# The normalised x on VectorE, K's low parts on GpSimd's queue, and another order of the last three groups, in a fused attention-and-scan kernel

## The chip, the cores and the metric

The kernel runs on the 8 cores of one Trainium2 chip; each core takes one image of the batch and no core talks to another. The metric is device time in microseconds (us) of the slowest core. Before the change it is 139.37 us, the median of 3 runs (139.09 to 139.74).

## The reference

x has the shape (8, 64, 128, 32): batch, rows, columns, channels. In the reference's own lines, shortened:

```python
q = _conv_same(X, Wq, bq); k = _conv_same(X, Wk, bk); v = _conv_same(X, Wv, bv)   # 3x3, dilation 2
scores = jnp.einsum('bhqf,bhkf->bhqk', q, k)          # one 128 x 128 matrix for each image row
attn = jax.nn.softmax(scores, axis=-1)
...
g = jax.nn.relu(conv_col(xcol + h) + b)               # _L1_conv_ref: a scan over the 128 columns, last first
...
x = x + _L0_conv_ref(_gn(x), ...)                     # _gn: each channel normalised over its image
x = x + _L1_conv_ref(_gn(x), ...)
```

The first half is attention along each image row on the normalised x. The second half normalises the sum again and runs a recurrence over 128 columns, each step of which needs the step before it.

## The kernel before, in words

Every core works in three stages. **Start:** it loads x, takes the statistics of the first normalisation and makes the scale and shift (`sc1`, `bi1`). **Attention** runs over 8 groups of 8 image rows (`NG` = 8, g from 0 to 7). **Scan:** after the statistics of the second normalisation, 128 dependent steps on TensorE and VectorE.

fp32 accuracy is kept by splitting operands into a float16 high part and a low part (the remainder), so that a product becomes two or three matmuls. One group goes through these steps:

- `normalise`: ScalarE writes `xn` = sc1 x raw + bi1 in fp32 (line 447; two halves with their own shifts for the first and the last group, lines 456 and 457). `xn` has two buffers.
- `hi` (ScalarE) makes the float16 part `xh`, `lo` (VectorE, line 759) the remainder `xl`.
- `conv_qk` and `conv_v` (TensorE, lines 950 and 918) multiply xh and xl with the high and low weights `wh` and `wlo`, which `split_weights` makes (VectorE, lines 744 and 748).
- `evac_qk` (ScalarE) writes `kk` (float16) and `qk` (fp32) from PSUM; `copy_hi` (VectorE, line 794) copies kk to `qq`; `lo_qk` (GpSimd, line 354) makes the remainder `qkl`. `move` (SyncE's queue) issues six DMAs that bring the parts of q and k to the partitions where the matmuls want them: two each for kk (line 273), the low parts of q (line 276) and the low parts of k, `kl` (line 278).
- `scores` (line 975) gives the row maxima (`row_max`, VectorE, line 807); `shifted_scores` computes the scores again, transposed, into the two banks of `ps_t`: kk times qq, kl times qq, and minus the maximum (lines 1009, 1015, 1020; in group 7 lines 994, 999, 1002).
- Two exponentials on ScalarE read both banks of ps_t: `pt` in fp32 and `ph` in float16 (lines 523 and 524). `lo_exp` makes the remainder `pl` (VectorE, line 813; for parts of groups 5 and 6 GpSimd, line 381).
- `evac_v` (ScalarE) and `lo_v` (VectorE, line 781) split v into `vh` and `vl`. `values` (line 918, ps_o) multiplies; `normed` divides by the row sums (VectorE, lines 773 and 775), `to_rows` transposes (line 1051), `residual` adds to x in `xo` (line 767) and `stats2` takes statistics (line 787).

After group 7, `first_parts` sums up the statistics of the groups so far, `last_parts` adds those of the last one (line 631), one matmul gathers them over the partitions, and a chain of small VectorE instructions gives the scale of the second normalisation.

The order is written out by hand: each engine's block lists its calls, `step(g)` is called for each group, and semaphores tie the engines together. Every engine runs its list strictly in order. A group's work is spread over several steps: in step g TensorE runs the scores of g, the q/k convolution of g + 2, the v convolution of g + 1 and the values of g - 1. A shifted score must not start before the exponentials of the group before it have read ps_t; the semaphores are `exp_done` and, in group 7, `shifted_first`, `shifted` and `exp_first`, since there the two banks are handled one after the other. `pl_pool` counts GpSimd's pieces of pl, `pl_done` VectorE's.

## Time and profile before

| | before |
|---|---|
| median of 3 runs (lowest to highest) | 139.37 us (139.09 to 139.74) |
| the profiled execution's own time | 139.35 us |
| its span on the slowest core, core 2 (all cores) | 137.5 us (136.0 to 137.5) |
| busy share of the span | TensorE 87%, VectorE 72%, ScalarE 65%, GpSimd 27% |
| granted TensorE clock, mean of core 2 | 0.724 |

The span runs from a core's first to its last instruction; the time of the execution is 1.85 us longer. All times below are of core 2 unless another core is named, in us from the start of the span. In a timeline the first number is the start and the second the duration; instructions overlap a little at their ends, so that the next one on an engine may start before the last one's duration is over. A bracket at the end of a row gives the idle time of the engine before the instruction and what ended it.

### The profile page before, as it was taken

How to read it: one execution, taken by the hardware profiler on the slowest of the kernel's cores; microseconds unless marked ns; L12 is line 12 of the kernel's file. 1: busy time of each engine (PE TensorE's matmuls, PEld its weight loads, DVE VectorE, ACT ScalarE, POOL GpSimd, SP SyncE). 2: the span in 40 equal slices, each digit the busy share in tenths (PEclk: the TensorE clock that was granted, in tenths of full speed). 3: DMA queues.
4: the chain of work that ended last, by engine and by line, in shares of the span. 5: the costliest groups of instructions: out<-in, count | busy, mean ns of one | idle time of the engine just before them, and what ended most of it. 6: DMA issues, size and time to landing. Idle time of an engine off the chain costs nothing.

```text
span 137.5 us, 4569 instructions; the slowest of 8 cores (136.0 to 137.5 us)
## 1 busy us (share of the span) xinstructions
PE 119.2 (87%) x1850; PEld 84.2 (61%) x1850; DVE 99.6 (72%) x406; ACT 89.8 (65%) x167; POOL 36.6 (27%) x70
## 2 busy tenths in 40 slices
PE   4996898999999999765168989999999999999980
PEld 1342445485775867654166668687777868777660
DVE  6769744868998898948675667777777776777762
ACT  4008798899997956682089979796967859332000
POOL 6912234208611315410042031313112221300200
PEclk9999999999999999995555555555555555555555
DMA  4999201111111111000000001010101010010101
GB/s 138 177 295 355 77 27 43 50 43 55 38 48 33 48 43 49 16 0 5 0 0 2 5 0 44 0 39 5 39 5 39 7 42 0 5 39 5 39 0 39
DMA packets 5640, 6.51 MB, mean 47 GB/s; under 512 B 1138, under 2 KB 4084, under 8 KB 5620
## 3 DMA queue, kind: packets, MB, share of 16 engines
q1 hardware_dynamic: 5620, 6.23, 15.5%
q8 instruction: 14, 0.23, 0.8%
q14 instruction: 6, 0.05, 0.1%
HBM read 3.57 MB, written 1.08 MB: 34 GB/s over the span
## 4 chain that ended last, share of the span: by engine, by line
PE 60%; DVE 12%; ACT 10%; issue 6%; DMA 4%; SPq 3%; POOL 2%; ACTq 0%; POOLq 0%; DVEq 0%
PE ps_t L1160 7%; PE ps_s L1160 7%; PE ps_s L930 6%; PE ps_qk L950 5%; PE ps_v L1160 4%; PE ps_o L1160 4%; DMA kl<-qkl 4%; PE ps_qk L1160 4%; PE ps_x L1160 3%; PE ps_v L918 2%; PE ps_s L1113 2%; PE ps_t L1113 2%; PE ps_o L918 2%; POOL qkl L354 2%; ACT ph L524 2%
## 5 line engine op out<-in xcount | busy, mean ns | idle before, releaser
L354 POOL TENSOR_TENSOR qkl<-qk,qq 128x512 f16<-128x512 f32 x8 | 9.3, 1159 | 24.7 <-ACT qk L477 16.6
L930 PE MATMUL ps_s<-xl 128*128 128x512 f16 x34 | 10.2, 463 | 2.1 <-DVE xl L666 2.1
L573 ACT ACTIVATE res<-xo,wtb 64x128 f32<-64x128 f32 x16 | 8.2, 510 | 5.6 <-POOL og L411 5.5
L807 DVE TENSOR_REDUCE nmax<-ps_s 128x8 bf16<-128x1024 f32 x8 | 9.7, 1213 | 0.9 <-PE ps_s L975 0.9
L543 ACT ACTIVATE xlh<-xo,affine 64x128 f16<-64x128 f32 x15 | 9.1, 606 | 1.4 <-DVE affine L662 1.1
L490 ACT ACTIVATE gst<-gst,eps 128x1 f32<-128x1 f32 x2 | 0.6, 294 | 13.4 <-DVE gst L638 13.4
L523 ACT ACTIVATE pt<-ps_t,s_scale 128x1024 f32<-128x1024 f32 x7 | 7.9, 1125 | 1.8 <-PE ps_t L1020 1.7
L813 DVE TENSOR_TENSOR pl<-pt,ph 128x1024 f16<-128x1024 f32 (+1 forms) x8 | 8.7, 1092 | 0.4 <-ACT ph L524 0.3
L411 POOL TENSOR_TENSOR og<-og,res 128x264 f32<-128x264 f32 x7 | 5.2, 739 | 13.0 <-ACT og L584 12.9
L543 ACT ACTIVATE xl<-xo,affine 64x128 f32<-64x128 f32 x14 | 8.4, 600 | 0.2
L759 DVE TENSOR_TENSOR xl<-xn,xh 128x512 f16<-128x512 f32 x8 | 6.4, 794 | 2.8 <-ACT xh L466 2.8
L930 PEld LDWEIGHTS ps_s<-xl 128*128 128x128 f16 x34 | 3.9, 120 | 7.1 <-issue 3.2
L918 PE MATMUL ps_v<-wh,xh 128*128 128x64 f16 x96 | 8.1, 193 | 0.1
L918 PE MATMUL ps_v<-wh,xl 128*128 128x64 f16 x96 | 8.0, 193 | 0.0
L918 PE MATMUL ps_v<-wlo,xh 128*128 128x64 f16 x96 | 8.0, 193 | 0.0
L476 ACT ACTIVATE kk<-ps_qk,bqk,scales 128x512 f16<-128x512 f32 x7 | 5.5, 783 | 3.7 <-PE ps_qk L950 3.3
L524 ACT ACTIVATE ph<-ps_t,s_scale 128x1024 f16<-128x1024 f32 x7 | 7.9, 1124 | 0.0
L401 POOL TENSOR_TENSOR xrl<-xr,xrh 128x128 f16<-128x128 f32 x7 | 2.9, 420 | 17.8 <-ACT xr L543 17.8
L404 POOL TENSOR_TENSOR xll<-xl,xlh 128x136 f16<-128x136 f32 x7 | 3.1, 442 | 14.4 <-ACT xl L543 14.4
L950 PE MATMUL ps_qk<-xl,wh 128*128 128x512 f16 x21 | 5.7, 379 | 0.6 <-DVE xl L759 0.6
L950 PE MATMUL ps_qk<-xh,wh 128*128 128x512 f16 x21 | 5.7, 380 | 0.6 <-ACT xh L454 0.6
L918 PE MATMUL ps_o<-vh,ph 128*128 128x33 f16 x64 | 5.8, 180 | 0.0
(283 smaller groups left out, 432.0 us busy)
## 6 DMA issues: line engine op xcount, KB each, us to landing
raw<-x_taps SPq DMA_DIRECT2D x8, 256.0 KB, 7.4
out<-og SPq DMA_DIRECT2D x8, 132.0 KB, 1.8
xo<-x_rows SPq DMA_DIRECT2D x3, 256.0 KB, 2.9
kk<-kk SPq DMA_DIRECT2D x16, 32.0 KB, 1.9
qq<-qkl SPq DMA_DIRECT2D x16, 32.0 KB, 1.9
kl<-qkl SPq DMA_DIRECT2D x16, 32.0 KB, 1.9
wtb<-w_conv SPq DMA_DIRECT2D x1, 289.0 KB, 6.3
xo<-x_rows SPq DMA_DIRECT2D x2, 128.0 KB, 5.5
```

Of the source, the lines that this page charges most:

```text
L354: nc.gpsimd.tensor_tensor(qkl[s][:], qk[s % 2][:], qq[s][:], ALU.subtract).then_inc(qkl_done, 1)
L523: nc.scalar.activation(pt[s2][:], ps_t[:], ACT.Exp, scale=s_scale[:])
L524: nc.scalar.activation(ph[s2][:], ps_t[:], ACT.Exp, scale=s_scale[:]).then_inc(exp_done, 1)
L543: return nc.scalar.activation(to, columns(frm, chunk, odd), ACT.Identity, bias=bi2[frm, 0:1], scale=sc2[frm, 0:1])
L573: nc.scalar.activation(late[to, :, t0:t0 + COLS], columns(frm, chunk, 1), ACT.Identity, bias=bv[frm])
L759: nc.vector.tensor_tensor(xl[s][:, :, DIL:DIL + W], xn[:, s % 2], xh[s][:, :, DIL:DIL + W], ALU.subtract).then_inc(lo_done, 1)
L807: nc.vector.tensor_reduce(nmax[s][:], ps_s[:], AX_X, ALU.max, negate=True).then_inc(max_done, 1)
L813: nc.vector.tensor_tensor(pl[s][:, halves], pt[s][:, halves], ph[s][:, halves], ALU.subtract).then_inc(pl_done, 1)
L918: last = nc.tensor.matmul(out_ap, lhsT, rhs, start=(n == 0), stop=(n == len(pairs) - 1))
L930: nc.tensor.matmul(ps_s[:, 0].rearrange("p t w -> p (t w)"), xl[3][:, 0, 0:P], xl[3][:, :, 0:W], start=True, stop=True)
L950: last = nc.tensor.matmul(conv_bank(g), w_[:, d, for_qk], x_[s][:, :, DIL * d:DIL * d + W], start=(w_ is wh and x_ is xh and d == 0), stop ...
L1160: mm = nc.tensor.matmul(acc(n), w_[:, d, :], state[:, d:d + width], start=False, stop=last and d == 1, skip_group_check=True)
```

## The change

- The fp32 `normalise` of groups 2 to 7 goes from ScalarE to VectorE, as one instruction for each group (two for group 7). On ScalarE it stood before `hi`; on VectorE it stands behind `lo` and `copy_hi` of earlier groups.
- VectorE's start of the attention has another order: `lo(0)` now stands ahead of the split of v's weights.
- The two DMAs of kl of groups 0, 1 and 7 (`BY_POOL`) are issued by GpSimd, right behind its `lo_qk` of that group, and no longer by SyncE.
- The shifted scores of group 6 go to the bank of `ps_qk` and the first bank of ps_t, those of group 7 to the second bank of ps_t and to ps_qk (`shifted_bank`). The exponentials of groups 5, 6 and 7 are made bank by bank, and `exp_half` tells of the first one. The shifted scores of group 7 stand ahead of `conv_v` of group 7.
- `pl`: GpSimd makes the first half of group 5 and all of groups 6 and 7, in halves; VectorE the second half of group 5.
- At the end `first_parts` sums over six groups and `last_parts` adds two; the division, the transposes (into ps_x and ps_s) and the residual of group 7 are done in two halves.

The core of the diff:

```diff
+BY_POOL = (0, 1, NG - 1)
...
+        parts = [sb("parts0", [P, R, 15]), sb("parts1", [P, R, 15])]
...
+        def shifted_bank(g, j):
+            last_qk = ps_qk[:].rearrange("p (t w) -> p t w", w=W)
+            if g == NG - 2:
+                return (last_qk, ps_t[:, 0])[j]
+            if g == NG - 1:
+                return (ps_t[:, 1], last_qk)[j]
+            return ps_t[:, j]
...
+                if g in BY_POOL:
+                    return
...
+                if g in BY_POOL:
+                    pool.wait_ge(qkl_done, g + 1)
+                    for j in range(2):
+                        pool.dma_start(kl[s][2 * C * j:2 * C * j + C],
+                                       qkl[s][2 * C * j + C:2 * C * (j + 1)]).then_inc(kl_by_pool[BY_POOL.index(g)], 16)
...
-            def lo_exp(g, s, halves):
-                pool.wait_ge(exp_done, g + 1)
+            def lo_exp(g, s, j):
+                if j == 0:
+                    pool.wait_ge(exp_half, g - (NG - 4))
+                else:
+                    pool.wait_ge(exp_done, g + 1)
                 pool.wait_ge(pv_mm, g - 1)
-                nc.gpsimd.tensor_tensor(pl[s][:, halves], pt[s][:, halves], ph[s][:, halves], ALU.subtract).then_inc(pl_pool, 1)
+                nc.gpsimd.tensor_tensor(pl[s][:, j], pt[s][:, j], ph[s][:, j], ALU.subtract).then_inc(pl_pool, 1)
...
-            lo_exp(NG - 3, 1, slice(1, 2))
-            lo_exp(NG - 2, 0, slice(0, 2))
+            lo_exp(NG - 3, 1, 0)
+            lo_exp(NG - 2, 0, 0)
+            lo_exp(NG - 2, 0, 1)
+            lo_exp(NG - 1, 1, 0)
+            lo_exp(NG - 1, 1, 1)
...
             hi(1, 1)
             act.wait_ge(qk_factors, 1)
             evac_qk(0, 0)
-            normalise(2, 2, 0)
             hi(2, 2)
             evac_v(0, 0)
             evac_qk(1, 1)
-            normalise(3, 3, 0)
             act.wait_ge(qk_scales, 1)
             def step(g, s, quarter):
@@ -518,23 +535,20 @@
                     hi(3, 3)
                     evac_v(1, 1)
-                if g < NG - 1:
-                    act.wait_ge(shifted, g + 1)
+                act.wait_ge(shifted, g + 1)
+                if g < NG - 3:
                     nc.scalar.activation(pt[s2][:], ps_t[:], ACT.Exp, scale=s_scale[:])
                     nc.scalar.activation(ph[s2][:], ps_t[:], ACT.Exp, scale=s_scale[:]).then_inc(exp_done, 1)
                 else:
-                    for j, (ready, full, done) in enumerate(((shifted_first, 1, exp_first), (shifted, NG, exp_done))):
-                        act.wait_ge(ready, full)
-                        nc.scalar.activation(pt[s2][:, j], ps_t[:, j], ACT.Exp, scale=s_scale[:])
-                        nc.scalar.activation(ph[s2][:, j], ps_t[:, j], ACT.Exp, scale=s_scale[:]).then_inc(done, 1)
-                if g == 0:
-                    normalise(4, 0, 1)
+                    for j, done in enumerate((exp_half, exp_done)):
+                        nc.scalar.activation(pt[s2][:, j], shifted_bank(g, j), ACT.Exp, scale=s_scale[:])
+                        nc.scalar.activation(ph[s2][:, j], shifted_bank(g, j), ACT.Exp, scale=s_scale[:]).then_inc(done, 1)
                 if exists(g + 4):
                     hi(g + 4, s)
-                if exists(g + 5):
-                    normalise(g + 5, (s + 5) % 4, quarter + (s + 5) // 4)
-                if g and exists(g + 1):
+                if g and g < NG - 2:
                     evac_v(g + 1, 1 - s2)
+                if g == NG - 1:
+                    evac_v(g, 1)
...
-            split_weights(for_v, 2)
...
+            def normalise(g):
+
+                dve.wait_ge(raw_in[g], 16)
+                dve.wait_ge(lo_done, g - 1)
...
+
+            lo(0, 0)
+            split_weights(for_v, 2)
+            lo(1, 1)
+            normalise(2)
             dve.wait_ge(ident_ok, 1)
             nc.vector.tensor_copy(identb[:], ident[:]).then_inc(identb_ok, 1)
-            lo(0, 0)
-            lo(1, 1)
             copy_hi(0, 0)
+            normalise(3)
             lo(2, 2)
...
                     copy_hi(2, 2)
+                    normalise(4)
                     lo(3, 3)
                     return
                 if exists(g + 3):
                     lo(g + 3, (s + 3) % 4)
                 if exists(g + 2):
                     copy_hi(g + 2, (s + 2) % 4)
+                if exists(g + 4):
+                    normalise(g + 4)
...
             row_max(NG - 2, 0)
             normed(NG - 4, 0)
-            lo_exp(NG - 3, 1, slice(0, 1))
+            lo_exp(NG - 3, 1, slice(1, 2))
+            row_max(NG - 1, 1)
             lo_v(NG - 2, 0)
-            row_max(NG - 1, 1)
             residual(NG - 4, 0)
             stats2(NG - 4)
             normed(NG - 3, 1)
-            lo_v(NG - 1, 1)
             residual(NG - 3, 1)
             stats2(NG - 3)
-            lo_exp(NG - 1, 1, slice(0, 1), exp_first)
             normed(NG - 2, 0)
-            lo_exp(NG - 1, 1, slice(1, 2))
+            lo_v(NG - 1, 1)
+            dve.wait_ge(bn2, NG - 2)
+            first_parts(1, bst[:, 0:NG - 2, :])
             residual(NG - 2, 0)
-            normed(NG - 1, 1)
+            dve.wait_ge(pv_mm, NG)
+            nc.vector.reciprocal(rs[1][:], ps_ov[:, :, C]).then_inc(recip, 1)
+            dve.wait_ge(recip, NG)
+            for t, done in enumerate((norm_first, norm_done)):
+                rows = slice(R * t, R * t + R)
+                nc.vector.tensor_tensor(on[1][:, rows], ps_ov[:, rows, 0:C], rs[1][:, rows].unsqueeze(2).to_broadcast([P, R, C]),
+                                        ALU.mult).then_inc(done, 1)
             stats2(NG - 2)
-            dve.wait_ge(bn2, NG - 1)
-            first_parts(1, bst[:, 0:NG - 1, :])
-            residual(NG - 1, 1)
+            for t, (ready, full, frm) in enumerate(((t_first, 1, ps_x[:, 0:W]), (t_mm, NG, ps_s[:, 0, 0, :]))):
+                dve.wait_ge(ready, full)
+                cols = xo[:, (2 * NG - 2 + t) * W:(2 * NG - 1 + t) * W]
+                last = nc.vector.scalar_tensor_tensor(cols, frm, unscale_v[:], cols, ALU.mult, ALU.add)
+                last.then_inc(resid if t else resid_first, 1)
+            dve.wait_ge(resid_first, 1)
             stats2(NG - 1)
             dve.wait_ge(bn2, NG)
-            last_parts(1, bst[:, NG - 1:NG, :])
+            last_parts(1, bst[:, NG - 2:NG, :])
...
                 pe.wait_ge(ql_moved[s], quarter * 32 + 32)
-                if not isinstance(g, int) or g >= 1:
+                if g == NG - 2:
+                    pe.wait_ge(exp_half, 1)
+                    pe.wait_ge(qk_done, NG)
+                elif g == NG - 1:
+                    pe.wait_ge(exp_done, NG - 2)
+                    pe.wait_ge(exp_half, 2)
+                elif g >= 1:
...
+                    pe.wait_ge(pl_pool, 1)
                 pe.wait_ge(v_done, g + 1)
                 if not isinstance(g, int) or g >= 1:
                     pe.wait_ge(norm_done, g)
                 for j in range(2):
-                    if g == NG - 1:
-                        pe.wait_ge(pl_done, NG - 1 + j)
+                    if g >= NG - 2:
+                        pe.wait_ge(pl_pool, 2 * (g - (NG - 2)) + 2 + j)
...
             scores(NG - 1, (NG - 1) % 4, (NG - 1) // 4)
             to_rows(NG - 4, 0)
             values(NG - 3, 1)
+            shifted_scores(NG - 1, (NG - 1) % 4, (NG - 1) // 4)
             conv_v(NG - 1, (NG - 1) % 4)
-            shifted_scores(NG - 1, (NG - 1) % 4, (NG - 1) // 4)
             to_rows(NG - 3, 1)
             values(NG - 2, 0)
             to_rows(NG - 2, 0)
             values(NG - 1, 1)
-            to_rows(NG - 1, 1)
+            pe.wait_ge(resid, NG - 1)
+            for t, (ready, full, to, done) in enumerate(((norm_first, 1, ps_x[:, 0:W], t_first),
+                                                         (norm_done, NG, ps_s[:, 0, 0, :], t_mm))):
+                pe.wait_ge(ready, full)
+                nc.tensor.transpose(to, on[1][:, R * t:R * t + R, :].rearrange("p r f -> p (r f)"), ident[:]).then_inc(done, 1)
```

**VectorE, the start of the attention.** In these rows wh and wlo of 3x64 are the split of v's weights, xl is `lo` of groups 0 to 2, qq `copy_hi` of group 0, and xn<-raw the new instruction. Before:

```order
L717 TENSOR_SCALAR bqk<-wtb,scales,factor 128x1
L744 TENSOR_SCALAR wh<-wtb,w_scale 128x3x64
L748 SCALAR_TENSOR_TENSOR wlo<-wtb,w_scale,wh 128x3x64
L797 CAST identb<-ident 128x128
L759 TENSOR_TENSOR xl<-xn,xh 128x4x128 x2
L794 COPY qq<-kk 128x512
L759 TENSOR_TENSOR xl<-xn,xh 128x4x128
```

With the change:

```order
L731 TENSOR_SCALAR bqk<-wtb,scales,factor 128x1
L771 TENSOR_TENSOR xl<-xn,xh 128x4x128
L758 TENSOR_SCALAR wh<-wtb,w_scale 128x3x64
L762 SCALAR_TENSOR_TENSOR wlo<-wtb,w_scale,wh 128x3x64
L771 TENSOR_TENSOR xl<-xn,xh 128x4x128
L813 TENSOR_SCALAR xn<-raw,affine 128x512
L825 CAST identb<-ident 128x128
L806 COPY qq<-kk 128x512
L813 TENSOR_SCALAR xn<-raw,affine 128x512
L771 TENSOR_TENSOR xl<-xn,xh 128x4x128
```

The first xl moved ahead of the two weight instructions, and two xn came in, one behind the second xl and one ahead of the third.

**GpSimd, from the lo_qk of group 4 to the end of the attention**, with the semaphores that each waits for. Before:

```order
L354 TENSOR_TENSOR qkl<-qk,qq 128x512 [waits qk_done,qq_done,scan_w_ok]
L354 TENSOR_TENSOR qkl<-qk,qq 128x512 [waits qk_done,qq_done] x3
L381 TENSOR_TENSOR pl<-pt,ph 128x512 [waits pv_mm,exp_done]
L381 TENSOR_TENSOR pl<-pt,ph 128x1024 [waits pv_mm,exp_done]
L417 TENSOR_SCALAR xr<-xo,affine 128x128 [waits gn2_ok,edges_ok,scan_w_ok]
```

With the change:

```order
L368 TENSOR_TENSOR qkl<-qk,qq 128x512 [waits qk_done,qq_done,scan_w_ok]
L368 TENSOR_TENSOR qkl<-qk,qq 128x512 [waits qk_done,qq_done] x3
L372 DMA kl<-qkl 32x512 [waits qkl_done]
L372 DMA kl<-qkl 32x512
L403 TENSOR_TENSOR pl<-pt,ph 128x512 [waits pv_mm,exp_half] x2
L403 TENSOR_TENSOR pl<-pt,ph 128x512 [waits pv_mm,exp_done]
L403 TENSOR_TENSOR pl<-pt,ph 128x512 [waits pv_mm,exp_half]
L403 TENSOR_TENSOR pl<-pt,ph 128x512 [waits pv_mm,exp_done]
L442 TENSOR_SCALAR xr<-xo,affine 128x128 [waits gn2_ok,edges_ok,scan_w_ok]
```

Two DMA issues now stand between the last lo_qk and the first pl, and there are five halves of pl where there were three. Two such pairs of issues stand at the start as well, behind the first and behind the second lo_qk.

**VectorE, the end of the attention**, from the residual of group 5 on (before) and from that of group 5 on (with the change). Before:

```order
L767 SCALAR_TENSOR_TENSOR xo<-ps_x,unscale_v,xo 128x256 [waits t_mm]
L787 BN_STATS bst<-xo 128x6 [waits resid]
L813 TENSOR_TENSOR pl<-pt,ph 128x512 [waits exp_first]
L773 RECIPROCAL rs<-ps_o 128x8 [waits pv_mm]
L775 TENSOR_TENSOR on<-ps_o,rs 128x256 [waits recip]
L813 TENSOR_TENSOR pl<-pt,ph 128x512 [waits exp_done]
L767 SCALAR_TENSOR_TENSOR xo<-ps_x,unscale_v,xo 128x256 [waits t_mm]
L773 RECIPROCAL rs<-ps_o 128x8 [waits pv_mm]
L775 TENSOR_TENSOR on<-ps_o,rs 128x256 [waits recip]
L787 BN_STATS bst<-xo 128x6 [waits resid]
L621 BN_AGGR first<-bst 128x2 [waits bn2]
L623 TENSOR_SCALAR parts<-own,first 128x4 [waits chain]
```

With the change:

```order
L785 RECIPROCAL rs<-ps_o 128x8 [waits pv_mm]
L787 TENSOR_TENSOR on<-ps_o,rs 128x256 [waits recip]
L793 SCALAR_TENSOR_TENSOR vl<-ps_v,vh 128x8x32 [waits vh_done]
L635 BN_AGGR first<-bst 128x2 [waits bn2]
L637 TENSOR_SCALAR parts<-own,first 128x4 [waits chain]
L638 TENSOR_SCALAR parts<-own,first 128x4
L639 TENSOR_SCALAR parts<-own 128x4
L779 SCALAR_TENSOR_TENSOR xo<-ps_x,unscale_v,xo 128x256 [waits t_mm]
L888 RECIPROCAL rs<-ps_o 128x8 [waits pv_mm]
L892 TENSOR_TENSOR on<-ps_o,rs 128x128 [waits recip]
L892 TENSOR_TENSOR on<-ps_o,rs 128x128
L799 BN_STATS bst<-xo 128x6 [waits resid]
```

The two pl are gone, and the sum over the earlier groups (first, parts) moved ahead of the division of the last group (the second rs).

## Rows read from the trace of the kernel before

**Rows 1.** Windows: stretch, its length, busy us of five engines, clock, DMA, GB/s.

```profile
13.60:25.18 11.58, 10.13 (x132) 5.67 (x133) 6.78 (x14) 9.74 (x17) 4.40 (x6) 1.00 0.16 52
25.18:47.14 21.96, 21.82 (x410) 15.38 (x411) 19.07 (x33) 20.93 (x30) 7.94 (x9) 1.00 0.17 45
47.14:66.75 19.61, 14.53 (x287) 11.01 (x284) 16.23 (x36) 11.24 (x16) 4.44 (x3) 0.87 0.09 22
69.69:134.30 64.61, 61.41 (x983) 47.20 (x983) 44.72 (x257) 42.73 (x98) 12.56 (x25) 0.50 0.05 17
```

**Rows 2.** The first line of the page.

```profile
span 137.5 us, 4569 instructions; the slowest of 8 cores (136.0 to 137.5 us)
```

**Rows 3.** Timeline of TensorE: start, duration, line, operation, idle before.

```profile
15.71 0.82 PE L950 MATMUL ps_qk<-xl,wh 128*128 128x512 f16 x3 [0.64 <-DVE xl L759]
...
23.96 0.40 PE L1015 MATMUL ps_t<-qq,kl 32*128 32x128 f16 x8 [0.52 <-DMA kl<-qkl]
...
30.48 0.40 PE L975 MATMUL ps_s<-kk,qq 32*128 32x128 f16 x8
...
41.69 0.40 PE L975 MATMUL ps_s<-kk,qq 32*128 32x128 f16 x8
...
47.14 0.40 PE L975 MATMUL ps_s<-kk,qq 32*128 32x128 f16 x8
...
53.38 0.40 PE L1009 MATMUL ps_t<-qq,kk 64*128 64x128 f16 x8 [0.28 <-ACT ph L524]
...
58.14 0.39 PE L999 MATMUL ps_t<-qq,kl 32*128 32x128 f16 x4 [0.79 <-DMA kl<-qkl]
```

**Rows 4.** Timeline of TensorE on core 3, the same instruction as the last.

```profile
57.17 0.39 PE L999 MATMUL ps_t<-qq,kl 32*128 32x128 f16 x4
```

**Rows 5.** Timeline of VectorE.

```profile
12.88 0.48 DVE L744 TENSOR_SCALAR wh<-wtb,w_scale 128x384 f16<-128x384 f32 x1
...
14.11 0.34 DVE L744 TENSOR_SCALAR wh<-wtb,w_scale 128x192 f16<-128x192 f32 x1
...
14.96 0.68 DVE L759 TENSOR_TENSOR xl<-xn,xh 128x512 f16<-128x512 f32 x1
...
41.80 0.21 DVE L773 RECIPROCAL rs<-ps_o 128x8 f32<-128x8 f32 x1 [0.39 <-PE ps_o L918]
...
53.72 1.29 DVE L813 TENSOR_TENSOR pl<-pt,ph 128x512 f16<-128x512 f32 x1
...
60.97 0.67 DVE L813 TENSOR_TENSOR pl<-pt,ph 128x512 f16<-128x512 f32 x1
...
63.69 0.21 DVE L773 RECIPROCAL rs<-ps_o 128x8 f32<-128x8 f32 x1 [0.20 <-PE ps_o L918]
...
66.41 0.18 DVE L631 TENSOR_TENSOR parts<-own,bst 128x24 f32<-128x24 f32 x1
```

**Rows 6.** Timeline of ScalarE.

```profile
13.87 0.58 ACT L457 ACTIVATE xn<-raw,affine 128x256 f32<-128x256 f32 x1
...
25.96 1.11 ACT L524 ACTIVATE ph<-ps_t,s_scale 128x1024 f16<-128x1024 f32 x1
...
58.96 0.69 ACT L528 ACTIVATE pt<-ps_t,s_scale 128x512 f32<-128x512 f32 x1 [1.54 <-PE ps_t L1002]
```

**Rows 7.** Groups by line: count, busy us, mean ns, idle before.

```profile
L447 ACT ACTIVATE xn<-raw,affine 128x512 f32<-128x512 f32 x6 | 4.8, 807 | 0.0
```

**Rows 8.** The tile kl: durations in ns (min/median/max), and landing times.

```profile
L278 SPq DMA_DIRECT2D kl<-qkl x16: 590/591/1406, 20.6 to 54.2; - x16
...
DMA to landing us min/median/max: 1.8/1.9/3.9
```

**Rows 9.** Timeline of GpSimd.

```profile
18.22 1.16 POOL L354 TENSOR_TENSOR qkl<-qk,qq 128x512 f16<-128x512 f32 x1 [3.61 <-ACT qk L477]
...
51.21 1.16 POOL L354 TENSOR_TENSOR qkl<-qk,qq 128x512 f16<-128x512 f32 x1 [4.11 <-ACT qk L477]
53.31 1.15 POOL L381 TENSOR_TENSOR pl<-pt,ph 128x512 f16<-128x512 f32 x1 [0.94 <-ACT ph L524]
```

More of the change, by code:

```diff
@@ L807, in row_max, with lo_exp @@
                 nc.vector.tensor_reduce(nmax[s][:], ps_s[:], AX_X, ALU.max, negate=True).then_inc(max_done, 1)
-            def lo_exp(g, s, halves=slice(0, 2), ready=exp_done):
-                dve.wait_ge(ready, g + 1 if ready is exp_done else 1)
+            def lo_exp(g, s, halves=slice(0, 2)):
+                dve.wait_ge(exp_done, g + 1)
                 nc.vector.tensor_tensor(pl[s][:, halves], pt[s][:, halves], ph[s][:, halves], ALU.subtract).then_inc(pl_done, 1)
```

78 lines of the change are left out of this document (32 added, 46 removed).

## The prediction

> **What bounds the kernel now.** I read the windows first [rows 1]. The scan, from 69.69 on, is 64.61 us of the 137.5; none of its instructions moves, and TensorE runs it at 0.50 of its clock throughout. The change can win or lose only before it, in three stretches. From 13.60 to 25.18 no engine is full (TensorE 10.1 of 11.6, ScalarE 9.7): chains of waits set the pace. From 25.18 to 47.14 TensorE is busy 21.8 of 22.0 and ScalarE 20.9. From 47.14 to 66.75 nothing is full again (TensorE 14.5 and VectorE 16.2 of 19.6): a tail in which three groups drain one after the other.
>
> Then the timeline of TensorE [rows 3], since its brackets say what each stretch waits for. In the first stretch it waits 0.64 for the low part of x of group 0 and 0.52 for kl of group 0. From 30.48 the scores of groups 2 to 5 follow each other; between the last two lie 5.45 (41.69 to 47.14), TensorE's own work for one group. In the tail it waits for ScalarE's ph at 53.38, because the shifted scores of group 6 need both banks of ps_t read, and for kl of group 7 at 58.14. This last landing was unlucky on core 2: core 3 is there at 57.17 [rows 4].
>
> All sums are made against the profiled execution, 139.35, beside a median of 139.37, so nothing has to be shifted between them.
>
> **Start of the attention.** xn of group 0 is ready at 14.45 (13.87 + 0.58 [rows 6]), but its low part starts at 14.96 [rows 5], behind the two instructions for v's weights. With lo(0) ahead of them it starts at 14.50: 0.46 gained, down to the kk and qk of group 0. The weight split then ends near 15.9, just when the v convolution wants it. ScalarE loses two xn here, of 0.81 each by their group [rows 7]; this puts xh of group 2 more than a microsecond earlier and removes a further small wait on TensorE, 0.14 by my count. VectorE makes xn of groups 2 and 3 while it waits for ScalarE.
>
> kl of group 0: GpSimd's lo_qk, now at 18.22 for 1.16 [rows 9], moves 0.47 forward and ends at 18.9. GpSimd then issues two DMAs itself. The trace has no DMA issue of GpSimd; call its length D. Bounds: 0 below, if GpSimd only hands the order on; above, 1.41, the longest of SyncE's 16 issues of kl [rows 8]. The nearest row is SyncE's median, 0.59, for the same transfer. GpSimd needs 1.7 times as long as VectorE for the same subtraction (1.15 against 0.67 [rows 5, 9]), so I take D = 1.0, 1.7 times 0.59. The second issue starts at 18.95 + D, and the data is there 1.9 [rows 8] plus D - 0.59 later: 20.26 + 2D = 22.3. TensorE, 0.60 earlier than now, wants it at 22.8. The wait of 0.52 is gone, and the matmuls of kl start 0.52 + 0.60 = 1.12 earlier, as do the first exponentials (ph ends at 25.96 + 1.11 = 27.07 now, near 25.95 then). SyncE has two issues fewer in front of kk of group 1, which therefore isn't late either.
>
> The Trainium skill, page "DMA: Bandwidth & Descriptors", section "Latency and other measured facts", puts the first byte at about 0.6 us for a hardware-generated DMA and about 1 us for GpSimd's: with that as D the sum stays as it is.
>
> From the end of ph to the scores of group 2 the chain is lo_exp, lo_v, conv_v, values: 30.48 - 27.07 = 3.41, all of it unchanged. So the scores of group 2 come 1.1 earlier. Behind them ScalarE, without its xn, no longer holds back the next step, worth 0.2 more. **Start: 1.3 gained.**
>
> kl of group 1 is the tighter case. lo_qk of group 1 waits for GpSimd's first pair of issues; the second pair lands at 21.46 + 4D = 25.5, wanted at 26.4. lo_qk of group 2 then runs from 20.2 + 4D = 24.2 to 25.4, and VectorE's lo_exp of group 0 follows at 25.95. Both fit at D = 1.0; from D = 1.2 on each 0.1 more costs 0.4.
>
> **Middle.** Price of an xn on VectorE: the nearest rows are its two weight instructions of the same kind, 0.48 for 384 columns and 0.34 for 192 [rows 5], that is 0.73 ns a column and 0.57 for 512. Bounds: ScalarE's 0.81 [rows 7] above, and 0.34, the 192-column row, below. About 0.1 of it overlaps its neighbours, so 0.47 is added to VectorE in each of three steps. VectorE waits 0.39 for TensorE at the end of a step (at 41.80 [rows 5]); that is the cover. The remaining 0.08 a step reaches TensorE only when VectorE's lo_v is late for the v convolution, and no instruction of TensorE from 36 to 47 carries a wait, so I count nothing. TensorE stays the bound at 5.45; ScalarE's freed time is idle time. With 0.81 instead it would be 0.3 a step, 0.9 at most in all.
>
> Here VectorE and GpSimd meet. The row shows it: pl of 128x512 takes VectorE 0.67 alone, but 1.29 when it starts at 53.72, inside GpSimd's own pl that runs from 53.31 to 54.46 [rows 5, 9]; it ends one bare duration after GpSimd. So whoever starts second waits. An xn stands right behind copy_hi, which is also what starts GpSimd's lo_qk; it begins before the copy's semaphore reaches GpSimd, so GpSimd waits, not VectorE, and qkl has more than a step of time.
>
> The Trainium skill, page "SBUF — State Buffer", section "Who interferes with whom", says that a VectorE copy or tensor_scalar in a two-port mode locks GpSimd out for the whole instruction, and section "SBUF: two separate sides" that this also holds up the descriptors of a DMA issued from GpSimd. By that rule the copy and the xn of the first steps (0.3 and 0.5) fall into GpSimd's second pair and kl of group 1 lands at 26.3, 0.1 ahead of need: the sum stays, and the margin of that landing shrinks from 0.9 to 0.1.
>
> **Tail.** Times from the scores of group 5, 47.14 now [rows 3], called 0. Before, last_parts stands at 66.41 [rows 5], that is 19.27.
> - Shifted scores of group 6 start at 5.8 (banks free) instead of 6.24 and end at 7.0; exponentials in halves of 0.6 (start to start, a little under the 0.69 of [rows 6]) from 7.2: first bank free at 8.45, all at 9.6.
> - GpSimd: lo_qk of group 7 ends at 5.23 (51.21 + 1.16 [rows 9]); two issues, 2.0; first half of pl of group 5 at 7.3, 1.15, done 8.45. Values of group 5 on TensorE 8.5 to 9.1: about half a microsecond later than before, TensorE idles ahead of them.
> - Shifted scores of group 7 at 9.2 (bank free 8.45, kl landed by 8.8) to 10.4. Before they ended at 12.9: the largest gain, 2.5.
> - Exponentials of group 7 from 10.6, four of 0.6, to 13.0; GpSimd's last half of pl 13.1 to 14.3 (VectorE did it in 0.67, so 0.5 is given back); values done 14.85; VectorE's division 15.1.
> - From the last division to last_parts: 66.41 - 63.69 = 2.72 now [rows 5], of which 0.72 (first_parts) moves ahead, so 2.0; the halves gain 0.1 at most, left out. last_parts at 17.1.
>
> 19.27 - 17.1 = 2.2. Of that 0.2 goes for twelve statistics in place of six. **Tail: 2.0 gained**, if TensorE's clock does not fall earlier than now; the windows give 0.87 for the tail, so it already falls inside it [rows 1], and I count nothing for it.
>
> Sum: 1.3 + 2.0 = 3.3. From it I take 0.5: part of the tail's gain is core 2's late landing, 58.14 against 57.17, while the slowest of 8 cores will again be one with some bad luck (136.0 to 137.5 now [rows 2]). 139.35 - 3.3 + 0.5 = 136.55.
>
> **Rivals.**
> 1. GpSimd's issues take longer than a microsecond, by themselves or by VectorE's locks. At D = 1.4 the start loses 0.8 and the tail 0.8 (two issues stand ahead of pl of group 5): 136.55 + 1.6 = 138.15. For: no row shows an issue of GpSimd, SyncE's go up to 1.41, and the 1.29 shows that the two engines hold each other up. Against: half of SyncE's 16 are at 0.59 or below.
> 2. Slower than before: the same mechanism at D = 2.0. kl of group 1 lands at 29.5, three microseconds late; lo_qk of group 2 falls on lo_exp; the tail's two issues cost 2.0 more. 3.3 - 4 x 0.8 - 2.0 = -1.9: 141.3. It turns from gain to loss at about D = 1.7.
> 3. VectorE becomes the bound in the middle: lo_qk gets ahead of xn, which then waits up to 1.0. VectorE's step would be 5.45 - 0.39 + 0.47 + 1.0 = 6.53, 1.1 too long, in the three steps of groups 5 to 7. 136.55 + 3.2 = 139.75. For: the 1.29 row. Against: the order of copy, xn and semaphore.
> 4. D as short as SyncE's 0.6: the tail is 0.8 better, and with no bad luck 139.35 - 4.1 = 135.25.
>
> **Chances.** Forecast, with rival 4 as its lower end: 0.60, own range 135.1 to 137.6. Rival 1: 0.19. Rival 3: 0.09. Rival 2: 0.12. The range of 8 in 10 reaches from 135.1 over rival 1 to 138.8. A measurement of this kernel can tell a change from none from about 0.5% on, 0.7 us. Faster than 138.67: the forecast's 0.60 and 0.16 of rival 1, 0.76. Within 0.5%: the rest of rival 1, 0.03, 0.06 of rival 3 and 0.03 of rival 2 near its break-even, 0.12. Slower: what is left of rivals 2 and 3, 0.12.
>
> **What will show it.** Right: low part of x of group 0 at 14.5; no wait for kl of groups 0 and 1; scores of group 2 near 29.3 and of group 5 near 45.8, 5.45 between them; TensorE idle about 0.9 ahead of the values of group 5; last_parts 17 after the scores of group 5; the scan as long as now. Wrong: GpSimd's issues well over 1 us, TensorE waiting for kl of group 1, lo_exp or xn on VectorE near twice their length, or steps longer than 5.45.

## The result: 138.15 us, and the profile after

The changed kernel took 138.15 us in the median (138.00 to 138.26), the kernel before, run beside it, 139.26: a ratio of 0.9914 (95% interval 0.9887 to 0.9941), 0.9% faster. The forecast was 136.55: right in sign, but 2.8 us of gain were forecast and 1.1 measured.

The profiled execution took 138.26. The first line of its page, and the windows of [rows 1] on its slowest core, core 0:

```profile
span 136.3 us, 4580 instructions; the slowest of 8 cores (135.1 to 136.3 us)
```

```profile
13.60:25.18 11.58, 9.45 (x124) 5.25 (x125) 8.14 (x18) 7.87 (x14) 5.77 (x10) 1.00 0.22 68
25.18:47.14 21.96, 21.11 (x374) 14.47 (x373) 20.71 (x34) 18.51 (x26) 8.55 (x9) 1.00 0.14 38
47.14:66.75 19.61, 15.55 (x339) 12.05 (x334) 17.10 (x41) 12.33 (x21) 9.17 (x9) 0.97 0.09 23
```

In the first stretch TensorE is busy 0.7 less than before; in the second VectorE 20.71 and TensorE no longer 21.8. Where TensorE waits now its timeline says, on core 0 (compare [rows 3]):

```profile
15.71 0.82 PE L989 MATMUL ps_qk<-xl,wh 128*128 128x512 f16 x3 [0.24 <-DVE xl L771]
...
22.36 0.39 PE L1014 MATMUL ps_s<-kk,qq 32*128 32x128 f16 x8 [1.48 <-DMA kk<-kk]
...
31.34 0.40 PE L1014 MATMUL ps_s<-kk,qq 32*128 32x128 f16 x8
...
36.79 0.40 PE L1014 MATMUL ps_s<-kk,qq 32*128 32x128 f16 x8
...
42.24 0.40 PE L1014 MATMUL ps_s<-kk,qq 32*128 32x128 f16 x8
...
46.74 0.26 PE L957 MATMUL ps_v<-wh,xh 128*128 128x64 f16 x3 [0.63 <-DVE vl L793]
...
48.49 0.40 PE L1014 MATMUL ps_s<-kk,qq 32*128 32x128 f16 x8
...
56.87 0.19 PE L957 MATMUL ps_o<-vh,ph 128*128 128x33 f16 x1 [0.52 <-DVE pl L840]
```

Two things stand there that were not forecast: 1.48 us for the moved k of group 0 ahead of the first scores (0.92 to 1.48 on the eight cores; none had such a wait before), and a step of 6.25 (42.24 to 48.49) among steps of 5.45 (31.34, 36.79, 42.24), on every core.

The slowest core is one of eight, and core 2 before and core 0 after had different luck. So the table takes the mean of all eight cores of a profiled execution, each stretch read from every core's timeline; three experiments that come below stand beside it.

| stretch, mean of 8 cores, us | before | after | e3 | e7 | e9 |
|---|---|---|---|---|---|
| to ScalarE's first xh of group 0 | 12.45 | 12.69 | 12.37 | 12.48 | 12.34 |
| from there to the scores of group 0 | 8.53 | 9.26 | 9.34 | 8.02 | 8.02 |
| scores of group 0 to those of group 3 | 15.36 | 14.42 | 14.42 | 14.56 | 14.57 |
| scores of group 3 to those of group 5 | 10.90 | 11.70 | 10.91 | 10.90 | 10.91 |
| scores of group 5 to last_parts | 18.44 | 16.87 | 16.94 | 16.91 | 16.88 |
| last_parts to the end of the span | 70.77 | 70.56 | 70.46 | 70.45 | 70.29 |
| span | 136.45 | 135.50 | 134.44 | 133.32 | 133.01 |

After against before: the start gains 0.21 (0.73 lost up to the scores of group 0, 0.94 gained behind them), the middle loses 0.80, the tail gains 1.57. The first and the last row, which the change does not touch, differ by 0.24 and 0.21 between the two executions. On core 2, the slowest before, that last stretch had been 19.27, with the wait of 0.79 for kl of group 7 [rows 3]; it is 16.86 to 16.88 on all cores now, so the slowest core gained 2.4 there.

**The wait at the start.** kk of group 0 is brought over by two DMAs of 32 KB. SyncE issues the first at 17.80 (17.75 before, on core 2); the second lands 3.9 us after its issue in place of the usual 1.9. The rows are SyncE's timeline; two lines of the DMA view of core 0 from 19.0 to 20.2 (queue, packets, MB, share of 16 engines; then issues, KB and us to landing); and three of the page, on instructions, on the instruction queue (a DMA queue that fetches program code) and on kk:

```profile
17.80 1.22 SPq L285 DMA_DIRECT2D kk<-kk  x2
```

```profile
q8 instruction: 1, 0.02, 7.8%
...
kk<-kk SPq DMA_DIRECT2D x1, 32.0 KB, 3.9
```

```profile
PE 118.3 (87%) x1850; PEld 83.2 (61%) x1850; DVE 102.7 (75%) x413; ACT 86.2 (63%) x164; POOL 43.0 (32%) x79
...
q8 instruction: 14, 0.23, 0.7%
...
kk<-kk SPq DMA_DIRECT2D x16, 32.0 KB, 1.9
```

One packet of the instruction queue, 0.23 MB / 14 = 16 KB, keeps one of the 16 DMA engines busy for 7.8% of 16 x 1.2 us = 1.5 us. It starts in the 0.05 us from 19.75 on, among the packets of the second DMA of kk; the starts of packets below are read to 0.05 us. 14 such packets stand against TensorE's 3700 instructions, one to 264; no other engine has so many, so I take them for TensorE's code; e1 and e7 below, which move them by adding instructions to TensorE alone, bear it out. The Trainium skill, page "Runtime: NRT & Kernel Launch", section "Instruction fetch mechanics", says that each sequencer fetches its instructions itself, by a DMA queue of its own, in blocks of 16 KiB or 256 instructions, and that crossing a block is mostly hidden. The sizes agree. Here the cost is not hidden from the kernel's own small transfer: the second DMA of kk, under way with the packet, is 2.0 us late.

**The long step.** The timelines of VectorE and GpSimd, for xn of group 6 and lo_qk of group 4, and for xn of group 7, in two halves, and lo_qk of group 5:

```profile
35.81 0.53 DVE L813 TENSOR_SCALAR xn<-raw,affine 128x512 f32<-128x512 f32 x1
...
41.08 0.41 DVE L816 TENSOR_SCALAR xn<-raw,affine 128x256 f32<-128x256 f32 x1
41.40 1.26 DVE L817 TENSOR_SCALAR xn<-raw,affine 128x256 f32<-128x256 f32 x1
...
36.03 1.33 POOL L368 TENSOR_TENSOR qkl<-qk,qq 128x512 f16<-128x512 f32 x1 [0.29 <-DVE qq L806]
41.25 1.26 POOL L368 TENSOR_TENSOR qkl<-qk,qq 128x512 f16<-128x512 f32 x1 [3.88 <-DVE qq L806]
```

The xn of group 6 starts before lo_qk, as argued, and lo_qk is the longer one. Of group 7 the first half starts before lo_qk too, but the second comes after it and ends just behind it: 0.85 lost. The Trainium skill, page "SBUF — State Buffer", section "Who interferes with whom", has it that of a VectorE instruction in a two-port mode and one of GpSimd whoever issues first holds the shared ports for its whole instruction, and the other waits. The trace agrees for xn, and it goes by single instructions, not by the two halves together.

### The profile page after: what moved, and what is told of

Read it like the earlier page. It is cut to its first block, busy times and chain, and to the rows that moved or that the text cites. A ratio compares the mean times of both kernels' runs of the same rounds, so it can differ in the third digit from the quotient of the medians.

```text
span 136.3 us, 4580 instructions; the slowest of 8 cores (135.1 to 136.3 us)
## 1 busy us (share of the span) xinstructions
PE 118.3 (87%) x1850; PEld 83.2 (61%) x1850; DVE 102.7 (75%) x413; ACT 86.2 (63%) x164; POOL 43.0 (32%) x79
## 4 chain that ended last, share of the span: by engine, by line
PE 55%; DVE 27%; ACT 8%; issue 6%; DMA 2%; SPq 0%; DVEq 0%; ACTq 0%
PE ps_t L1198 7%; PE ps_s L1198 7%; PE ps_s L969 6%; DVE pl L840 5%; PE ps_v L1198 4%; PE ps_o L1198 4%; PE ps_qk L1198 4%; PE ps_x L1198 4%; PE ps_v L957 3%; DVE nmax L834 3%; DVE xl L771 2%; DMA kk<-kk 2%; PE ps_o L957 2%; PE ps_s L1151 2%; PE ps_t L1151 2%
## 5 line engine op out<-in xcount | busy, mean ns | idle before, releaser
L368 POOL TENSOR_TENSOR qkl<-qk,qq 128x512 f16<-128x512 f32 x8 | 9.8, 1219 | 22.2 <-DVE qq L806 13.3
L426 POOL TENSOR_TENSOR xrl<-xr,xrh 128x128 f16<-128x128 f32 x7 | 2.9, 420 | 17.8 <-ACT xr L557 17.8
L840 DVE TENSOR_TENSOR pl<-pt,ph 128x1024 f16<-128x1024 f32 (+1 forms) x6 | 7.8, 1305 | 0.0
L771 DVE TENSOR_TENSOR xl<-xn,xh 128x512 f16<-128x512 f32 x8 | 6.9, 857 | 1.2 <-ACT xh L485 0.8
L403 POOL TENSOR_TENSOR pl<-pt,ph 128x512 f16<-128x512 f32 x5 | 5.8, 1161 | 1.7 <-ACT ph L545 1.7
L957 PEld LDWEIGHTS ps_v<-wh,xh 128*128 128x128 f16 x96 | 5.1, 98 | 1.9 <-DVE vl L793 1.2
```

The source lines that it names most:

```text
L368: nc.gpsimd.tensor_tensor(qkl[s][:], qk[s % 2][:], qq[s][:], ALU.subtract).then_inc(qkl_done, 1)
L403: nc.gpsimd.tensor_tensor(pl[s][:, j], pt[s][:, j], ph[s][:, j], ALU.subtract).then_inc(pl_pool, 1)
L771: nc.vector.tensor_tensor(xl[s][:, :, DIL:DIL + W], xn[:, s % 2], xh[s][:, :, DIL:DIL + W], ALU.subtract).then_inc(lo_done, 1)
L840: nc.vector.tensor_tensor(pl[s][:, halves], pt[s][:, halves], ph[s][:, halves], ALU.subtract).then_inc(pl_done, 1)
L957: last = nc.tensor.matmul(out_ap, lhsT, rhs, start=(n == 0), stop=(n == len(pairs) - 1))
```

## Experiments

Each kernel starts from the changed one unless it says otherwise. Times go by ratios to the kernel before, which ran beside them at medians of 139.78 (e1 to e4), 139.39 (e5 to e8) and 139.44 (e9 to e12).

### e1 to e4: the code packet, GpSimd's issues, the order of xn and copy

e1 splits warm-up matmuls, so that TensorE's code is 32 instructions further on:

```
-            keep_warm(WARM[0])
+            keep_warm(WARM[0], split=16)   # 16 of 25 as two matmuls of 256 columns
```

> The changed kernel, with 16 of TensorE's 25 first warm-up matmuls split into two of half the width: the same columns, 32 more instructions ahead of everything else on TensorE. Theory A: the wait of 0.92 to 1.48 us that all cores of the changed kernel show for the moved k of group 0, ahead of the first scores, comes from a packet of 16 KB on the instruction queue (one, at 19.75 on core 0, over 1 us of one DMA engine) that falls on the second half of that move; with 32 instructions more the packet goes out about 2 us earlier, when nothing is in flight. It expects that packet near 17.5, no wait for kk ahead of the scores of group 0, these 0.9 to 1.4 earlier (near 20.9), and a time of 137.0 to 137.5 instead of 138.15. Rival B: the move is late because GpSimd's two new transfers of kl of group 0 go out while it is under way. It expects the wait unchanged (0.9 to 1.5) and 138.15.

137.96 (ratio 0.9872, 0.9831 to 0.9912). The packet left at 16.6 to 17.4, before the move was issued; no core waits for kk; the scores of group 0 come 1.24 earlier from ScalarE's first xh (8.02 after 9.26). Theory A holds there. Of the 1.24 only 0.6 us reached the time by the ratios (0.2 by the medians), and the interval overlaps with the changed kernel's, so the time by itself settles nothing. The next packet had moved too: in the tail, on four of the eight cores last_parts came 0.7 to 2.2 later than the 16.87 of the changed kernel. TensorE's timeline on cores 0 and 3, and the window 55 to 60 of cores 0, 3 and 4:

```profile
55.91 0.23 PE L1044 MATMUL ps_t<-qq,kk 64*128 64x128 f16 x1 [0.59 <-DMA qq<-qkl]
...
56.00 0.23 PE L1044 MATMUL ps_t<-qq,kk 64*128 64x128 f16 x1 [0.61 <-DMA qq<-qkl]
```

```profile
55.00:60.00 5.00, 4.41 (x81) 4.00 (x78) 2.32 (x6) 2.95 (x6) 2.84 (x3) 0.66 0.00 0
...
55.00:60.00 5.00, 3.57 (x102) 3.14 (x98) 3.69 (x10) 3.55 (x7) 3.44 (x4) 1.00 0.02 4
...
55.00:60.00 5.00, 3.84 (x99) 3.23 (x95) 4.15 (x12) 3.99 (x8) 3.90 (x4) 1.00 0.01 3
```

Core 0 waited 0.59, its granted clock was 0.66 in the mean of that window, and last_parts came at 19.04; core 4 waited 0.15, kept 1.00 and had 17.10. Of the 1.9 us between them only 0.44 is the longer wait; the rest was lost at a lower clock. But the length of the wait does not decide the clock: core 3 waited 0.61, kept 1.00 and had 17.55. So the expectation of e7 below reads these cores wrongly where it ties 0.66 to every wait of 0.59 and more. What lowered the clock on two of the eight cores stays open.

e2 takes GpSimd's issues away:

```
-BY_POOL = (0, 1, NG - 1)
+BY_POOL = ()
```

> The changed kernel, with every kl moved by SyncE as before: GpSimd issues no transfer. Rival B (GpSimd's new transfers hold up the move of kk of group 0): the wait ahead of the first scores is gone, these are at 20.9 and not 22. Theory A (a packet of the instruction queue holds it up): the packet stays at 19.75 and so does a wait of 0.9 to 1.5 ahead of the scores of group 0; in addition kl of group 0 is issued behind the moved q, near 21.3, and kk of group 1 behind that, so the scores of group 1 come 0.5 to 1.0 later than in the changed kernel, and kl of group 7 later in the tail. Time by A 138.8 to 139.8, by B 137.3 to 138.2.

140.76 (1.0093, 1.0058 to 1.0128). The wait for kk is there on all cores (1.03 to 1.57): rival B falls. Of what A expected besides, the later scores of group 1 did not come (scores 0 to 3 unchanged), and the tail was worse: it loses 1.85 in the mean, since kl of group 7 is back behind SyncE's other issues, here on core 0:

```profile
58.60 0.23 PE L1049 MATMUL ps_t<-qq,kl 32*128 32x128 f16 x1 [1.50 <-DMA kl<-qkl]
```

On the five cores that kept a granted clock of 1.00 from 55 to 60 the tail is 1.1 to 1.4 longer; on the other three, at 0.77 to 0.87, it is 2.5 to 3.1. So GpSimd's issues earn their gain in the tail, and nothing at the start as long as kk is late there.

e3 makes xn ahead of the copy, which releases lo_qk:

```
-                if exists(g + 2):
-                    copy_hi(g + 2, (s + 2) % 4)
                 if exists(g + 4):
                     normalise(g + 4)
+                if exists(g + 2):
+                    copy_hi(g + 2, (s + 2) % 4)
```

> The changed kernel, with VectorE's normalised x of group g+4 made ahead of the copy of the k of group g+2 in steps 1 to 3, so that GpSimd's low part, which waits for that copy, cannot start while the normalised x is being made. Theory C: the second half of the normalised x of group 7 took 1.26 us instead of 0.41 because GpSimd's low part of group 5 ran at the same time, and the step from the scores of group 4 to those of group 5 took 6.25 us instead of 5.45 for it, on all cores. It expects that half at 0.41, this step at 5.45, and 137.35 (138.15 less 0.8). Rival D: that step is longer because VectorE's work of it is longer in any order (two instructions in place of one, 0.2 more) and GpSimd's low part then falls on another instruction of VectorE: the step stays at 5.9 to 6.3 and the time at 137.8 to 138.2.

137.17 (0.9818, 0.9782 to 0.9855, clear of the changed kernel's 0.9887 to 0.9941). Theory C holds in both its numbers, the half at 0.41 and the step at 5.45 (the table's 10.91 for two); D falls. VectorE and GpSimd on core 0:

```profile
40.44 0.41 DVE L816 TENSOR_SCALAR xn<-raw,affine 128x256 f32<-128x256 f32 x1
40.76 0.41 DVE L817 TENSOR_SCALAR xn<-raw,affine 128x256 f32<-128x256 f32 x1
41.08 0.29 DVE L806 COPY qq<-kk 128x512 f16<-128x512 f16 x1
...
41.45 1.16 POOL L368 TENSOR_TENSOR qkl<-qk,qq 128x512 f16<-128x512 f32 x1 [4.25 <-DVE qq L806]
```

e4 has the edits of e1 and e3.

> Both edits together: the 32 more instructions ahead on TensorE and the normalised x ahead of the copy. If A and C are both right and lie one behind the other on the path (the start and step 4), the gains add: 1.0 and 0.8, 136.35. If what is gained at the start is given back by the step that follows (VectorE's step of 5.45 from the scores of group 2 on is what it is), the time is that of the normalised x alone, 137.35.

137.63 (0.9843, 0.9794 to 0.9891), not 136.35. Start and middle gained both (scores of group 5 at 45.90 in the mean, 48.07 after), and the tail gave 0.8 of it back as in e1: core 7, with a wait of 1.01 for the moved q of group 7 and a granted clock of 0.66, had last_parts at 19.42; cores 2, 3 and 6, with waits of 0.60 to 0.67, kept 1.00 and had 17.5 to 17.8.

### e5 to e8: what sets the time of the packet

e5 is the kernel before, with `keep_warm(WARM[0], split=4)`: 8 instructions more.

> The kernel before, with 4 of TensorE's 25 first warm-up matmuls split into two of half the width: 8 more instructions ahead, nothing else. In the kernel before the packet of the instruction queue was at 20.5 (cores 0, 1 and 2) and fell on the moves of the low parts of group 0; in the changed kernel it is at 19.7. Theory A: 8 instructions earlier on TensorE it is at 19.4 to 19.9 and falls on the moved k of group 0, as in the changed kernel: TensorE waits 0.8 to 1.5 for kk ahead of the scores of group 0, which come near 22 and not 21, and the waits of 0.5 to 0.9 for kl of group 0 go; scores of group 2 0.2 to 0.6 later, time 139.4 to 140.0 against 139.3. So the loss at the start of the changed kernel would have nothing to do with what the change says. Rival: the wait for kk belongs to the changed order or to GpSimd's issues; scores of group 0 unchanged near 21.

139.68 (1.0013, 0.9983 to 1.0043), and the packet did not move: 20.0 to 20.8. Theory A in this form, a packet placed by the count of TensorE's instructions alone, missed.

e6 gives xn back to ScalarE:

```
+            normalise(2, 2)      # ScalarE; likewise 3, 4, and g + 5 in each step
             hi(2, 2)
...
-            normalise(2)         # VectorE; likewise 3, 4, and g + 4 in each step
```

> The changed kernel, with the normalised x of groups 2 to 7 made by ScalarE where the kernel before makes it; order, banks and GpSimd's issues as changed. Theory C: the step from the scores of group 4 to those of group 5 is 5.45 again (no VectorE instruction of the normalised x is there to be held up), a gain of 0.8; the other steps stay at 5.45 if what VectorE saves (0.55 each) lies beside TensorE's 5.3 to 5.45 of work per step, and ScalarE at 18.5 plus 4 times 0.8 of 22 us holds out; the step from group 2 to group 3 goes from 5.45 to 5.7, as in the kernel before. Time 137.4 to 138.0. Rival E: VectorE's 0.55 are what the middle needs and ScalarE bounds it: the steps go to 5.6 to 5.8 each and the time to 138.3 to 139.

136.71 (0.9813, 0.9773 to 0.9852), better than C and E both expected, and clear of the changed kernel. The step of C is 5.45 again; the surprise was the start. TensorE on core 0:

```profile
20.68 0.40 PE L1022 MATMUL ps_s<-kk,qq 32*128 32x128 f16 x8
...
23.28 0.40 PE L1051 MATMUL ps_t<-qq,kk 64*128 64x128 f16 x8 [0.40 <-DMA qq<-qkl]
```

No wait for kk, though TensorE's program is that of the changed kernel, instruction for instruction; in its place six cores wait 0.35 to 0.50 for the moved low part of q. What the packet does follow is ScalarE's xh of group 2, for whose end TensorE's convolution of that group waits (theory A2):

| eight cores each | packet after the issue of kk's move | packet after the end of xh of group 2 | wait for kk |
|---|---|---|---|
| before | 2.65 to 2.80 | 0.97 to 1.12 | none |
| after | 1.85 to 2.00 | 1.04 to 1.21 | 0.92 to 1.48 |
| e3 | 1.85 to 2.00 | 1.05 to 1.20 | 1.00 to 1.58 |
| e6 | 2.75 to 2.90, one 3.45 | 1.07 to 1.22, one 1.78 | none |

The distance to xh is the same in all, the one to the issue is not. The changed kernel has no xn of group 2 ahead of this xh on ScalarE, which ends 0.9 earlier for the move of kk (0.79 after its issue on core 0, 1.67 before). ScalarE's timeline of the kernel before, core 2, and of the changed one, core 0:

```profile
17.96 0.81 ACT L447 ACTIVATE xn<-raw,affine 128x512 f32<-128x512 f32 x1
18.80 0.63 ACT L466 ACTIVATE xh<-xn 128x512 f16<-128x512 f32 x1
```

```profile
17.97 0.62 ACT L485 ACTIVATE xh<-xn 128x512 f16<-128x512 f32 x1
```

It would also fit e5 and e1: with 8 instructions more the block would still end behind that wait, with 32 more before it. No row shows where a block ends.

e7 and e8 build on e3. e7 cuts 17 warm-up matmuls into four each, 102 instructions; e8 makes the low part of the exponentials of group 5 by VectorE alone:

```
-            lo_exp(NG - 3, 1, 0)                  # GpSimd, first half
-            lo_exp(NG - 3, 1, slice(1, 2))        # VectorE, second half
+            lo_exp(NG - 3, 1)                     # VectorE, whole
```

> The normalised x ahead of the copy (137.2 alone), and 17 of the 25 warm-up matmuls cut into four each: 102 more instructions ahead on TensorE. With 32 more, the packet of the instruction queue cleared the moved k of group 0, but the one that was at 55 to 57 went to 52 to 53, on the moved low part of q of group 7: TensorE waited 0.15 to 1.0 for it there, and on the cores where the wait was 0.59 and more the granted clock was 0.66 from 55 to 60 instead of 1.00, which cost 2 us. Theory A expects of 102 more: the first packet near 15.5, no wait for kk; the late one near 50.5 to 51, ahead of the moves of group 7's low parts: no wait for them or under 0.3, the clock at 1.00 from 55 to 60 on all cores, and both gains in full, 136.1 to 136.5. If it falls on the moved k of group 7 instead, the scores of group 7 come 0.5 to 1 late and the time is 136.8 to 137.5.

136.15 (0.9763, 0.9726 to 0.9801): packets at 15.2 to 17.0, no wait for kk, the tail at 16.85 to 17.05 on all cores. Both losses are gone, and the scan starts 2.05 earlier than after (66.20 against 68.25 in the mean of the cores).

> The normalised x ahead of the copy (137.2 alone), and the low part of the exponentials of group 5 made by VectorE whole, in one instruction of 1.2 us. In the changed kernel GpSimd makes its first half (1.17 us) and VectorE the second, which takes 1.74 us while GpSimd's runs, against 0.68 for such a half alone. If the two hold each other up, the whole by VectorE ends 0.4 to 0.5 earlier than the half did: TensorE's wait ahead of the values of group 5 goes from 0.5 to 0 or 0.1, the largest values of group 7 come 0.5 earlier, and the time is 136.7 to 136.9. Rival: the tail waits for the moves of group 7, not for VectorE, and nothing is gained: 137.1 to 137.3.

136.84 (0.9815, 0.9774 to 0.9855). The rows of after (VectorE's half and GpSimd's) and of e8:

```profile
55.07 1.74 DVE L840 TENSOR_TENSOR pl<-pt,ph 128x512 f16<-128x512 f32 x1
...
55.08 1.17 POOL L403 TENSOR_TENSOR pl<-pt,ph 128x512 f16<-128x512 f32 x1
```

```profile
53.68 1.21 DVE L839 TENSOR_TENSOR pl<-pt,ph 128x1024 f16<-128x1024 f32 x1
```

In the trace the tail is 0.47 shorter (16.47 after e3's 16.94), as expected; in the times the gain against e3 is not resolved, since the two intervals lie on each other.

### e9 to e12: the packet moved by ScalarE's order, and the best versions

e9 is e3 with one line of ScalarE moved:

```
+            evac_v(0, 0)
             hi(2, 2)
-            evac_v(0, 0)
```

> The normalised x ahead of the copy (137.2 alone), and on ScalarE the eviction of the values of group 0 ahead of the fp16 x of group 2 instead of behind it, so that this is ready 0.3 later (still ahead of the convolution that reads it). Theory A2: the packet of the instruction queue leaves 1.0 to 1.2 after ScalarE has ended the fp16 x of group 2, as on all cores of the kernel before and of the changed one, for TensorE's sequencer stands at the wait for it; the changed kernel has that x 0.75 us earlier in relation to the move of kk of group 0, and so its packet falls 1.9 after that move's issue instead of 2.7. It expects the packet 2.2 to 2.3 after the issue, behind the second half of kk: the wait for kk ahead of the scores of group 0 goes or falls under 0.3, a wait for the moved q of group 0 of up to 0.5 may come; time 136.2 to 136.8. If the packet does not follow that x, it stays at 1.9, the wait of 1.0 to 1.5 stays, and the time is 137.2.

136.01 (0.9753, 0.9721 to 0.9786). xh of group 2 ends 0.3 later for the move of kk, the packet follows it (1.02 to 1.23 behind its end) and leaves 2.10 to 2.30 after the issue: no core waits for kk. Slight waits come behind it on some (0.17 for the moved q of group 0, 0.31 and 0.40 for kk of group 1). TensorE and ScalarE on core 2:

```profile
18.38 0.63 ACT L485 ACTIVATE xh<-xn 128x512 f16<-128x512 f32 x1
...
20.97 0.40 PE L1014 MATMUL ps_s<-kk,qq 32*128 32x128 f16 x8
```

e10 is e3 with `normalise(2, 2)` on ScalarE, ahead of `hi(2, 2)`, and no longer on VectorE.

> The normalised x ahead of the copy (137.2 alone), and the normalised x of group 2 alone made by ScalarE again, ahead of its fp16 x, which is 0.75 later for it. Theory A2: the packet is 2.6 to 2.8 after the issue of the move of kk of group 0, as in the kernel before; no wait for kk, scores of group 0 near 20.8; the packet falls on the moved low parts of q of group 0 instead, for 0.4 to 0.5 us ahead of the scores against the largest values, as in the kernel with all of the normalised x on ScalarE; time 136.5 to 136.9. If the wait for kk has another cause it stays at 1.0 to 1.5, and the time is 137.2.

136.75 (0.9794, 0.9757 to 0.983): packet 2.75 to 3.00 after the issue, no wait for kk, 0.47 for the moved q of group 0 on core 0. The packet and the wait for kk are as A2 says in both runs; the time of e9 is 0.2 below its expected range.

> Three edits of the earlier runs at once: the normalised x ahead of the copy, 102 more instructions ahead on TensorE (136.15 with these two), the low part of the exponentials of group 5 whole on VectorE (0.3 less where it was tried). If the gains add, 135.8; if the earlier moves of group 7 then end last in the tail, 136.1.

e11 joins e7 and e8: 135.93 (0.9747, 0.9714 to 0.9779), the fastest, though e9's and e7's intervals overlap with it. Its tail is no shorter than e7's (16.99 and 16.91): core 4, for one, waits 0.69 for the moved q of group 7.

> As the run before it, but the normalised x of groups 2 to 7 on ScalarE as in the kernel before: what moving it to VectorE is worth where neither the packets of the instruction queue nor GpSimd spoil it. From the traces: the step from the scores of group 2 to those of group 3 is 5.45 with VectorE making it and 5.77 with ScalarE, all later steps are 5.45 in both, the start differs by 0.1. It expects 136.1, 0.3 more than the run before. If VectorE's load bounds the tail or the start instead, it is equal or faster, 135.5 to 135.8.

e12 is e11 with xn on ScalarE as in e6: 136.27 (0.9765, 0.9734 to 0.9796). 0.34 slower by the medians, but the intervals overlap, and the traces don't bear it out: in the mean of the cores the scores of group 0 come 0.11 later and those of group 3 another 0.20 (14.74 against 14.54), while the tail is 0.27 shorter (16.72 against 16.99). Whether xn on VectorE is worth anything once both losses are cured is not shown.

## Why the prediction was right in sign and too large

- **Low part of x of group 0 earlier**: forecast 0.46; it starts 0.40 earlier behind ScalarE's first xh (2.17 after 2.57 in the mean of the cores). With the further 0.14 the scores of group 0 were to come 0.60 earlier; they come 0.51 earlier where no packet is in the way (8.53 to 8.02 in e7 and e9). Right but for 0.1.
- **Price of GpSimd's issues, D = 1.0**: too high. The changed kernel's tile kl has GpSimd's row that was missing (durations in ns), and the issues of groups 0 and 1 stand in its timeline with a wait of 0.3 for its own result ahead of them:

```profile
L372 POOL DMA_DIRECT2D kl<-qkl x6: 496/510/718, 19.7 to 54.6; - x6
```

```profile
19.69 1.22 POOL L372 DMA_DIRECT2D kl<-qkl  x2 [0.31 <-POOL qkl L368]
22.66 1.01 POOL L372 DMA_DIRECT2D kl<-qkl  x2 [0.29 <-POOL qkl L368]
```

  0.51 each; SyncE's 0.59 was the better row [rows 8], and scaling it by what a subtraction costs had no ground. Rivals 1 and 2 fall with it, though rival 1's 138.15 is what was measured: the same time for another reason. TensorE waits for kl of neither group 0 nor group 1, as forecast; whether VectorE holds up GpSimd's descriptors, the rule that I weighed, no run here shows. The Trainium skill, page "DMA: Bandwidth & Descriptors", section "Latency and other measured facts", puts the first byte at about 0.6 us for a hardware-generated DMA and about 1 us for GpSimd's. The landings here do not show that difference: kl lands 1.8 after the issue in the median from either engine.
- **Start, 1.3 gained**: this step failed. Without the packet on kk the two stretches are 22.58 (e7) against 23.89: 1.31, so the terms add up rightly. The changed kernel got 0.21 of it, as TensorE waited 0.92 to 1.48 for kk of group 0. The missing term is in the sentence that ScalarE's two xn fewer put xh of group 2 earlier: I counted that as a small gain, and it is what moved the packet onto kk. e6, e9 and e10, which delay that xh, each take the wait away.
- **Middle, nothing gained or lost**: this step failed as well, by 0.80. The price of an xn was right (0.54 against 0.57), and for groups 2 to 6, one instruction each, VectorE indeed gets ahead of lo_qk. But the xn of group 7 is two instructions, and its second half is behind: rival 3's mechanism, in one step of its three. It is e3 that shows it.
- **Moving xn to VectorE.** Both losses hang on it: without its move (e6) the other changes stand at a ratio of 0.9813, with it at 0.9914. As it was made, this part of the change cost time.
- **Tail, 2.0 gained**: 1.57 in the mean of the cores, 2.4 against core 2, whose late landing I had read as luck. last_parts stands at 16.87 after the scores of group 5, forecast 17.1, or 17.3 with the 0.2 for the statistics. The idle ahead of the values of group 5 is 0.52 and not 0.9: GpSimd's half of pl is done 7.8 after the scores of group 5 and not 8.45, as D was less, and TensorE waits for VectorE's half, which takes 1.74 beside it and which the sum did not price. TensorE's granted clock in this stretch, for which I counted nothing, also changed: 0.87 to 0.96 on the cores before, 0.98 to 1.00 after. Among the cores of e3 those at 0.93 have a tail of 17.0 and those at 1.00 one of 16.9, so by my estimate from these rows 0.1 to 0.2 of the gain is the clock's. e2 shows that GpSimd's issue for group 7 is a necessary part of this gain. What each of the reordered instructions of the tail gives was not tried alone.
- **The 0.5 kept back** for the slowest core was not needed for the tail; the eight cores now lie within 1.2 us (135.1 to 136.3), 1.5 before.
